# Fourth expert stage: the mask product moves from VectorE to GpSimd

**Profile.** The page is one execution under the profiler, slowest core; times in us unless marked ns, Lnnn a source line. Parts: engine busy times, 40 slices in busy tenths (PEclk is TensorE's granted clock), DMA queues, the critical chain, the costliest instruction groups (busy, mean ns, idle before and its releaser), DMA issues.

```text
span 1857.8 us, 25249 instructions
## 1 busy us (share of the span) xinstructions
PE 1649.1 (89%) x7956; PEld 1254.2 (68%) x7956; DVE 1214.2 (65%) x2874; ACT 954.0 (51%) x1854; POOL 639.9 (34%) x706
## 2 busy tenths in 40 slices
PE   6989997699999999999999888989889888888899
PEld 6979987477776767676767655666556555555565
DVE  5552446686768686867677857765357677777865
ACT  3612414566565656565655646565535555553532
POOL 2940302355554545454545432321002222211100
PEclk9989977799999999999999989999899999999999
DMA  5002001495423333333334462231000111112232
GB/s 89 1 2 25 1 6 39 126 207 130 100 94 92 92 91 94 89 97 89 98 87 120 125 167 69 71 85 35 18 18 24 29 29 29 46 35 73 86 103 92
DMA packets 131637, 134.83 MB, mean 73 GB/s; under 512 B 57106, under 2 KB 75794, under 8 KB 131506
## 3 DMA queue, kind: packets, MB, share of 16 engines
q1 hardware_dynamic: 121360, 132.29, 27.3%
q10 hardware_dynamic: 10146, 0.94, 0.5%
HBM read 127.87 MB, written 5.31 MB: 72 GB/s over the span
## 4 chain that ended last, share of the span: by engine, by line
PE 41%; DVE 19%; ACT 11%; issue 8%; POOL 3%; DMA 1%; SPq 1%; DVEq 0%; ACTq 0%; POOLq 0%
PE ypsum L1197 4%; PE flow_G L100 4%; PE flow_G L102 4%; PE flow_G L101 4%; DVE flow_a L1766 2%; DVE flow_a L1772 2%; PE flow_U L100 2%; DVE flow_phi L1550 2%; PE flow_U L102 2%; PE flow_U L101 2%; POOL flow_alo L1870 2%; PE ypsum L1178 2%; PE flow_U L1178 2%; ACT flow_ahi L1227 1%; PE flow_side L100 1%
## 5 line engine op out<-in xcount | busy, mean ns | idle before, releaser
L1870 POOL TENSOR_TENSOR flow_alo<-flow_a,flow_ahi 128x512 fp32r<-128x512 f32 x264 | 341.6, 1294 | 338.1 <-ACT flow_ahi L1227 337.6
L100 PE MATMUL flow_G<-xn_hi,flow_hi 128*128 128x512 f32 x520 | 280.7, 540 | 39.2 <-DVE flow_a L1766 20.7
L1766 DVE TENSOR_TENSOR flow_a<-flow_G,flow_mask 128x512 f32<-128x512 f32 x256 | 175.8, 687 | 162.2 <-ACT flow_G L1403 138.4
L1403 ACT ACTIVATE flow_G<-flow_G 128x512 f32<-128x512 f32 x256 | 149.0, 582 | 140.6 <-PE flow_G L102 140.0
L1772 DVE TENSOR_TENSOR flow_a<-flow_U,flow_a 128x512 f32<-128x512 f32 x296 | 204.6, 691 | 9.9
L101 PE MATMUL flow_G<-xn_lo,flow_hi 128*128 128x512 f32 x520 | 210.7, 405 | 0.0
L102 PE MATMUL flow_G<-xn_hi,flow_lo 128*128 128x512 f32 x520 | 210.2, 404 | 0.0
L1227 ACT ACTIVATE flow_ahi<-flow_a 128x512 fp32r<-128x512 f32 x264 | 165.3, 626 | 85.9 <-DVE flow_a L1772 84.4
L100 PEld LDWEIGHTS flow_G<-xn_hi,flow_hi 128*128 128x128 f32 x520 | 101.0, 194 | 105.4 <-issue 44.3
L100 PE MATMUL flow_U<-xn_hi,flow_hi 128*128 128x512 f32 x328 | 132.9, 405 | 17.4 <-DVE flow_a L1772 15.7
L101 PE MATMUL flow_U<-xn_lo,flow_hi 128*128 128x512 f32 x328 | 131.3, 400 | 0.0
(11 more groups left out here) (565 smaller groups left out, 3927.9 us busy)
## 6 DMA issues: line engine op xcount, KB each, us to landing
flow_mask<-mask_rows_top SPq DMA_DIRECT2D x512, 128.0 KB, 3.1
flow_mask<-mask_rows_top SPq DMA_DIRECT2D x64, 256.0 KB, 3.8
flow_mask<-mask_rows_zone SPq DMA_DIRECT2D x64, 256.0 KB, 3.2
flow_step_masks<-mask_rows_steps SPq DMA_DIRECT2D x32, 256.0 KB, 3.2
x<-in_L_attn_x SPq DMA_DIRECT2D x8, 256.0 KB, 5.6
flow_raw<-in_L_ffn_expert_gate_k SPq DMA_DIRECT2D x16, 128.0 KB, 3.6
flow_raw<-in_L_ffn_expert_up_k SPq DMA_DIRECT2D x16, 128.0 KB, 3.7
flow_raw<-in_L_ffn_expert_down_k SPq DMA_DIRECT2D x16, 128.0 KB, 4.1
```

The costliest lines, as they stand in the source:

```text
L100: pe.matmul(out, w_hi, x_hi, start=start, stop=False)
L1403: act.activation(gate, gate, ACT.Silu).then_inc(ev["r_done"], 1)
L1766: dve.tensor_tensor(out, G[at % 2].psum[:, :], weight, ALU.mult).then_inc(ev["t_done"], 1)
L1870: pool.tensor_tensor(alo[i][:, :], acts[i][:, :], ahi[i][:, :].bitcast(F32), ALU.subtract)\
```

**Starting point.**

| what | value |
|---|---|
| median of three runs | 1855.2 us |
| the profiled execution's own time | 1859.51 us |
| its span in the trace | 1857.8 us |
| busy: PE, DVE, ACT, POOL | 1649.1, 1214.2, 954.0, 639.9 us |
| 1650 to 1700 us: busy PE, DVE, ACT, POOL | 40.82, 39.01, 27.12, 7.04 us of 50 |
| 1700 to 1750 us | 41.16, 35.38, 24.22, 9.19 us of 50 |
| 1750 to 1800 us | 42.77, 35.91, 19.37, 1.62 us of 50 |
| 1800 to 1840 us | 40.00, 23.33, 11.30, 0.00 us of 40 |
| granted TensorE clock, 1650 to 1840 us | 0.93 to 0.97 |

**Reference program.**

```python
def _L3_ffn_ref(x, Wg, Wu, Wd, Wr, temperature):
    weights = _routing_weights(x, Wr, temperature)
    gate = jnp.einsum('btd,edi->beti', x, Wg)
    up = jnp.einsum('btd,edi->beti', x, Wu)
    h = jax.nn.silu(gate) * up
    e_out = jnp.einsum('beti,eid->betd', h, Wd)
    return jnp.einsum('bte,betd->btd', weights, e_out)
...
x = x + _L3_attn_ref(_layernorm(x, axis=-1), ...)
x = x + _L3_ffn_ref(_layernorm(x, axis=-1), ...)
```

**Modification.** In the fourth expert stage GpSimd multiplies the silu tile by the mask, in place in SBUF, and counts `t_done`. VectorE waits for that count and for the up bank, and keeps one product a chunk. GpSimd takes a chunk after the side steps placed at or before it in its own program.

```diff
                 def scale(at):
                     h, g, c = plan.chunk[at]
                     out = b_tile(at)[:, :] if h.direct else acts[at % A_RING][:, :]
+                    if h.direct:
+                        dve.wait_ge(ev["t_done"], plan.counted[at])
+                        dve.wait_ge(ev["u_done"], plan.up[at])
+                        dve.tensor_tensor(out, U[at % 2].psum[:, :], out, ALU.mult).then_inc(ev["a_done"], 1)
+                        return
                     if h.masked(c):
                         weight = mask_of(dve, at)
                     dve.wait_ge(ev["r_done"], plan.relu[at])
-                    if h.direct:
-                        dve.tensor_tensor(out, out, weight, ALU.mult).then_inc(ev["t_done"], 1)
-                    elif h.masked(c):
+                    if h.masked(c):
                         if at >= A_RING:
...
+                def weigh(at):
+                    weight = mask_of(pool, at)
+                    pool.wait_ge(ev["r_done"], plan.relu[at])
+                    pool.tensor_tensor(b_tile(at)[:, :], b_tile(at)[:, :], weight, ALU.mult).then_inc(ev["t_done"], 1)
+
                 steps = plan.steps("pool")
...
                     elif at and at - 1 < hosts[1].end and not is_fused(at - 1):
                         weighted(at - 1)
+                    elif hosts[3].first <= at < hosts[3].end:
+                        weigh(at)
```

**Predicted.** TensorE was taken to set the time from about 1,650 to 1,850 us, except 17.5 us waiting for up banks VectorE hadn't drained. Sum: -5.5 + 2.5 + 2 = -1 us, giving 1854 us, range 1847.5 to 1860.5.

**After the run.** The kernel needs nearly the same time, 0.33% more.

The changed kernel takes 1864.38 us (median of 14 runs) against 1857.22 us of the kernel before beside it (14 runs): a ratio of 1.0033, 95% interval 1.0017 to 1.005. It is slower by about 6 us (7.2 between the two medians); faster by 1 us was forecast, and the time lies outside the predicted range.

What follows compares the result with a forecast made beforehand.

Steps and rivals of the forecast that it cites:

- mutual slowing of the two engines: Rival: GpSimd's numerator holds VectorE up at every group, their accesses slow each other, time 1861 us; any slower outcome 0.16.
- Each wait of TensorE for an up bank: Where VectorE is behind with side work: 0.7 us less per wait, six or so of nine waits, -4 us.
- the earlier side work: VectorE's side work in the fourth expert stage starts earlier: another -1 or -2 us.
- chunks weighted late behind GpSimd's own side work: Chunks behind GpSimd's attention work weighted 2 to 3 us later, reciprocal 1.6 us later: +1 to +1.5 us in two groups.
- waits that end with silu: Waits that end with ScalarE's silu grow by 0.7 us each, two or three of them: +2 us.
- the undisturbed stretch: Product with the up bank ends near 1815.0 instead of 1814.35, bank not wanted before about 1816.5: no loss.
- the tail: The last chunk's output is wanted some 2.8 us after it is ready, so the tail doesn't grow.
- GpSimd's rate suffices: GpSimd gains 64 products of about 1.28 us, 82 us in all, 1.28 of about 2.27 us a chunk.

**Why the prediction was wrong.**

A gain of 1 us was forecast, and the kernel lost about 6. The main cause of the loss: VectorE's side instructions (attention, normalisation, choice of experts) are held up while GpSimd's 128x512 mask product runs, which costs 8 us, and the prediction had no term for it. Three kernels, run on one chip beside the kernel before at 1855.71 us, show it step by step:

- GpSimd runs two products of 128x4 in place of the mask product, of nearly the same total length (the mask is left out), and VectorE doesn't wait for them: 1844.40 us, 11.3 us less than before. This is what VectorE's relief is worth.
- The same, but VectorE waits for GpSimd as in the change: 1854.72 us. The wait costs 10.3 us and takes nearly all of the relief back.
- The changed kernel, VectorE waiting for the real 128x512 product: 1862.67 us, 8.0 us more. VectorE waits for GpSimd as long as with the short products (98.1 us against 98.9), but it is busy in the stage for 101.63 us instead of 93.47, with the same 207 instructions.

All the ratios to the kernel before, each to 0.0013 to 0.0023; the kernels of the second and third line leave the multiplication by the mask out:

| GpSimd's product in the stage | VectorE waits for it | VectorE doesn't wait |
|---|---|---|
| 128x512, the mask | 1.0033 and 1.0045 (the changed kernel) | 1.0014 |
| 128x4, two short ones | 1.0006 and 1.0001 | 0.9953 |
| none | - | 0.9925 |

Down a column only GpSimd's product changes. Across a row the wait changes side: where VectorE doesn't wait, the product follows VectorE's and only the down product waits for it. Both columns show the cost of the 128x512 operands: 0.44% in the left one, where the two kernels ran on one chip, and 0.6% in the right one, from two chips; the intervals of these pairs don't overlap.

The steps of the prediction:

- The step that failed: mutual slowing of the two engines was named only as a rival, on the way to 1861 us, by one mask product that took 0.96 us beside GpSimd instead of 0.69, and stood in the sum with nothing. It is a term of 8 us. In the kernel before GpSimd had few long instructions in the stage; with 64 more, VectorE's instructions were lengthened by 8.6 us, against 1.3 us. The Trainium skill states in "SBUF — State Buffer", section "Who interferes with whom", that a VectorE instruction with two SBUF inputs contends with a GpSimd instruction that reads SBUF, that a tensor_scalar can contend in a mode that uses both ports, and that on trn2 a tensor_reduce never does. The traces agree: a 128x32 product of two SBUF tiles went from 0.18 to 0.64 us and a 128x4 tensor_scalar from 0.17 to 0.95 us beside GpSimd's product, while a reduction kept 0.19 us, and none of the 64 products that read PSUM and SBUF took over 0.693 us.
- Each wait of TensorE for an up bank was to shrink by 0.7 us where VectorE is behind, -5.5 us with the earlier side work. Both sides of this were sized too small. With no mask product at all the kernel took 1840.28 us against 1853.4, a gain of 13 to 14 us, and the waits for up banks fell from 17.5 to 8.4 us. But in the changed kernel VectorE's product stands waiting for GpSimd, all side work behind it stands as well, and these waits are 17.7 us; with the short products and VectorE waiting they are 14.7 us.
- Against it stood +2.5 us for chunks weighted late behind GpSimd's own side work and +2 us for waits that end with silu. The mechanism is there: behind GpSimd's numerator of the attention VectorE stood for 3.17 us, and with the short products the kernel lost 1.2 us at that chunk, within the +1 to +1.5 us forecast; with the real ones it lost 2.4 us. But all such waits together cost 10.3 us and not 4.5. It was taken for the exception: VectorE also stood for 3.14 us ahead of the last choice of experts, where GpSimd had no side work.
- Without the slowing, the net would have come out as forecast: -1 us predicted, 1854.72 against 1855.71 us measured with the short products. That is luck, since the relief and the wait were both sized at half or less and cancel.
- No loss in the undisturbed stretch and none in the tail: right. The lag behind the kernel before is constant from the 45th of the 64 silus to the last, to 0.02 us.
- GpSimd's rate suffices, its product takes about 1.28 us: right, the median was 1.28 us.
- Not forecast at all: most of the lost time shows as busy time of TensorE. Of the stage's 6.9 us only 2.1 are idle; 4.8 are the same 631 matmuls at a mean granted clock of 0.93 instead of 0.96.

What stays open: how much of the loss is the delay itself and how much the lower clock that follows TensorE's stalls was not separated. The kernels with short products also hand unmasked values to the down product; whether the values alone change the time was not tested, but the longer instructions of VectorE, which are what the slowing rests on, don't hang on it.

**What to carry to other kernels.**

Taking a product from an engine frees it only as far as that engine doesn't then wait for the same product in front of its other work; here the relief was 11.3 us and the wait took back 10.3. Put the work that moves behind the point where its old engine is done with the tile, and let only the late consumer wait. Before work goes to GpSimd, list what VectorE runs at that time. Products of two SBUF tiles, scans and tensor_scalars, even of four columns, were held here until GpSimd's 128x512 product ended (64 such products lengthened them by 8.6 us); products with one input in PSUM and reductions were not. Turning the order round, so that VectorE doesn't wait, isn't enough while the operands stay: that kernel took 1855.46 us against 1853.4, no gain. Price both by a run without the product and one with short operands before tuning the hand-over.

**What the runs showed of the hardware.**

Length in time isn't what holds VectorE up. With GpSimd's product replaced by two on 128x4 elements, its 128x4 power took 1.01 us, and VectorE's tensor_scalar ran inside such a span at 0.17 us and two 128x256 products of SBUF tiles started in it at 0.42 us each (start us, us):

```profile
1682.07 1.01 POOL L1885 TENSOR_TENSOR flow_r<-flow_r,half_neg 128x4 f32<-128x4 f32 x1 [0.70 <-ACT flow_a L1398]
1682.26 0.17 DVE L1648 TENSOR_SCALAR flow_sum<-flow_sum 128x4 f32<-128x4 f32 x1
1682.47 0.42 DVE L1581 TENSOR_TENSOR flow_zone_pairs<-flow_zone_exps 128x256 f32<-128x256 f32 x1
1682.81 0.42 DVE L1582 TENSOR_TENSOR flow_zone_pairs<-flow_zone_exps 128x256 f32<-128x256 f32 x1
```

Around the choice for the last group, GpSimd:

```profile
1785.79 1.01 POOL L1885 TENSOR_TENSOR flow_r<-flow_r,half_neg 128x4 f32<-128x4 f32 x1 [0.17 <-POOL flow_q L1888]
1786.87 0.20 POOL L1888 TENSOR_TENSOR flow_q<-flow_r,half_neg 128x4 f32<-128x4 f32 x1
1787.29 1.26 POOL L1885 TENSOR_TENSOR flow_r<-flow_r,half_neg 128x4 f32<-128x4 f32 x1 [0.22 <-ACT flow_a L1398]
```

A 128x32 product of VectorE's began at 1786.26, inside the first power, and kept its 0.18 us. The third line shows the reverse: a power that started just behind VectorE's 128x256 products of SBUF tiles took 1.26 us instead of 1.01. Beside GpSimd's 128x512 product of 1.28 us the same kinds of VectorE's instructions took up to 1 us longer; beside a power of 1.01 us on four columns they lost 0.05 us at most.

TensorE's clock after its longest stall, in the changed kernel: stretches ahead of 5.14 us of waiting, in it, right behind it, and later (length, then PE, PEld, DVE, ACT, POOL busy; the granted clock is the third number from the end):

```profile
1786.00:1797.00 11.00, 10.56 (x38) 6.78 (x37) 5.34 (x11) 5.88 (x10) 5.83 (x5) 1.00 0.30 103
1798.40:1803.40 5.00, 0.00 (x0) 0.00 (x0) 4.52 (x17) 0.56 (x1) 1.26 (x1) 0.88 0.53 136
1803.50:1808.70 5.20, 5.20 (x12) 3.19 (x13) 1.20 (x2) 0.00 (x0) 0.00 (x0) 0.50 0.00 0
1809.50:1814.00 4.50, 4.50 (x20) 3.02 (x19) 0.98 (x2) 1.64 (x4) 2.55 (x2) 1.00 0.16 58
```

With the full clock (2.4 GHz) TensorE stood idle for 5 us; the next 5.2 us it worked at 0.50, the lower level (1.2 GHz), a matmul in 0.63 us instead of 0.40, and then at 1.00 again. The kernel before does the same behind its shorter stall of 3.33 us (0.50 over the next 5.1 us).
